# Rebuilding the opening of an eight-core convolution and two-layer FFN kernel: other load queues, staged TensorE fillers, and another order of the first weight slots

## What was changed

The small loads stay on SyncE's queue, and the length goes behind the zeros of `kern`; the index and the identity (split off from the other constants) go behind the slot loads 2 to 7. ScalarE issues the loads of `x_r` and slots 0 and 1, after it has a table load behind it and the parameters have landed. The write of `k_f` follows on SyncE's queue, the reads are four of 256 KB in place of five, and slots 2 to 7 wait for all reads to land. TensorE runs fillers of 512 columns of bf16 from the start, in stages that wait for steps of the making of K (6, 6, 5, 4), then 10 behind the making of K and 30 behind the landing of the write; those ahead of the first layer are 3 instead of 18. Slots 0 to 2 are shared between VectorE and ScalarE in another way, and the first gate product waits for half of the last head's split result.

```diff
@@ -50,9 +50,9 @@
 SCALED_AHEAD = 4
-BY_ACT = 2
-SCALED_FIRST = 4
-EARLY = 4
+BY_ACT = 1
+HALVES_BY_ACT = (0, BY_ACT + 1)
+EARLY = 2
@@ -63,11 +63,12 @@
 EXPM1_0, EXPM1_1, EXPM1_2 = 4.381072049742467, (-1.1496966701076692, 15.246086502983456), (5.322075110613886, 15.330670839335289)
-TOEPLITZ = [(0, slice(0, L // 2)), (0, slice(L // 2, L))] + [(h, slice(0, L)) for h in range(1, HPC)]
+TOEPLITZ = [(h, slice(0, L)) for h in range(HPC)]
 LAST_ROWS = [(t, slice(i * L // 2, (i + 1) * L // 2)) for t in range(TB) for i in range(2)]
 HRING = 4
 LATE = NC1 - HRING
-BUSY_KERNEL, BUSY_MASK, BUSY_TAIL, BUSY_STEP = 38, 18, 11, 3
+BUSY_RATES, BUSY_H, BUSY_THETA, BUSY_TABLES = 6, 6, 5, 4
+BUSY_WRITE, BUSY_READ, BUSY_MASK, BUSY_TAIL, BUSY_STEP = 10, 30, 3, 11, 3
...
@@ -272,18 +274,13 @@
             sp.dma_start(par_sb[:], par).then_inc(in_par, 16)
-            sp.dma_start(con[:], const).then_inc(in_con, 16)
+            sp.dma_start(con[:, 0:C_ID], const[:, 0:C_ID]).then_inc(in_con, 16)
+            sp.dma_start(drow[:], d_row).then_inc(in_d, 16)
             sp.dma_start(scale0[:].rearrange("p f c -> p (f c)"),
                          bass.AP(tensor=sc0.tensor, offset=0, ap=[[0, P], [1, NC0 * 3 * KB]])).then_inc(in_sc, 16)
-            load_slot(0)
-            sp.dma_start(drow[:], d_row).then_inc(in_d, 16)
-            sp.dma_start(x_r[:], x_rev).then_inc(in_xr, 16)
-            sp.dma_start(len_i[:], bass.AP(tensor=length.tensor, offset=0, ap=[[0, P], [1, BATCH]])).then_inc(in_len, 16)
-            sp.dma_start(idx_i[:], bass.AP(tensor=index.tensor, offset=0, ap=[[0, P], [1, BATCH]])).then_inc(in_idx, 16)
-            for n in range(1, EARLY):
-                load_slot(n)
             sp.wait_ge(consts_set, 1)
             sp.dma_start(kern[:, 0:P - 1], zeros[:]).then_inc(kern_zero, 16)
+            sp.dma_start(len_i[:], bass.AP(tensor=length.tensor, offset=0, ap=[[0, P], [1, BATCH]])).then_inc(in_len, 16)
@@ -292,9 +289,13 @@
                                                       ap=[[1, P], [1, at.stop - at.start]])).then_inc(in_t[i], 16)
+            for i in range(len(TOEPLITZ)):
+                sp.wait_ge(in_t[i], 16)
             for n in range(EARLY, RING):
                 load_slot(n)
             sp.dma_start(x_n[:], x_nat).then_inc(in_xn, 16)
+            sp.dma_start(idx_i[:], bass.AP(tensor=index.tensor, offset=0, ap=[[0, P], [1, BATCH]])).then_inc(in_idx, 16)
+            sp.dma_start(con[:, C_ID:NCONST], const[:, C_ID:NCONST]).then_inc(in_id, 16)
             for n in range(RING, SLOT_1 + 5):
...
@@ -321,6 +324,9 @@
             pool.tensor_tensor(den[:], den[:], a_square[:], ALU.add).then_inc(pool_chain, 1)
+            pool.wait_ge(in_d, 16)
+            pool.wait_ge(lag0_zero, 1)
+            pool.tensor_copy(dm[:, :, 0], drow[:]).then_inc(lag0_ready, 1)
             pool.wait_ge(pool_chain, 3)
@@ -357,8 +363,19 @@
+            def keep_busy_early(n):
+                for i in range(n):
+                    pe.matmul(IDLE[:], junk[:, 0, 0:P], junk[:, 0], start=True, stop=True)
             pk = PK[0:NA, 0:HPC * NB].rearrange("a (h b) -> a h b", b=NB)
+            pe.wait_ge(filler_set, 1)
+            keep_busy_early(BUSY_RATES)
+            pe.wait_ge(rates_ready, 1)
+            keep_busy_early(BUSY_H)
+            pe.wait_ge(h_ready, 1)
+            keep_busy_early(BUSY_THETA)
+            pe.wait_ge(theta_ready, 1)
+            keep_busy_early(BUSY_TABLES)
             pe.wait_ge(lag0_ready, 1)
@@ -367,8 +384,9 @@
-            pe.wait_ge(xr_hi, 1)
-            keep_busy(IDLE, BUSY_KERNEL)
+            keep_busy_early(BUSY_WRITE)
+            pe.wait_ge(kern_in, 16)
+            keep_busy_early(BUSY_READ)
@@ -390,10 +408,12 @@
-            def gate_up(n, c, mv_hi, mv_lo):
+            def gate_up(n, c, mv_hi, mv_lo, halves=None):
                 for w in range(2):
                     for k in range(KB):
+                        if halves is not None and w == 0 and k % (KB // 2) == 0:
+                            pe.wait_ge(halves, k // (KB // 2) + 1)
                         at = block(w * KB + k)
@@ -412,12 +432,11 @@
             keep_busy(IDLE, BUSY_MASK)
-            pe.wait_ge(y_split, HPC)
             for c in range(NC0):
                 pe.wait_ge(w_lo_done[0], c + 1)
                 if c >= 2:
                     pe.wait_ge(mul_done, c - 1)
-                gate_up(c, c, y_hi, y_lo).then_inc(gu_done, 1)
+                gate_up(c, c, y_hi, y_lo, y_split if c == 0 else None).then_inc(gu_done, 1)
                 if 2 <= c < NC0 - 2:
...
@@ -570,17 +590,25 @@
                 if n < SLOT_A:
-                    if part or n < BY_ACT:
+                    if part:
                         act.wait_ge(w_dn_scaled, n + 1)
                     else:
-                        if n == BY_ACT + 1:
-                            act.wait_ge(w_half_scaled, 1)
-                        act.wait_ge(w_scaled, 2 * (n - BY_ACT + 1) - (n > BY_ACT))
+                        if n in HALVES_BY_ACT:
+                            act.wait_ge(w_half_scaled, HALVES_BY_ACT.index(n) + 1)
+                        act.wait_ge(w_scaled, 2 * (n + 1) - sum(m <= n for m in HALVES_BY_ACT))
                 act.activation(high(n, cols), raw(n, cols), ACT.Copy).then_inc(w_hi_done[part], 1)
             gate_up_blocks, down_blocks = range(2 * KB), range(2 * KB, 3 * KB)
-            act.wait_ge(in_sc, 16)
+            def early_slot(n):
+                act.dma_start(w_raw[:, n, 0:sum(PARTS[n])], source(n)).then_inc(in_w[n], 16)
+
+            act.wait_ge(consts_set, 2)
+            act.activation(warm[:], epsb[:], ACT.Sin)
+            act.wait_ge(in_par, 16)
+            act.dma_start(x_r[:], x_rev).then_inc(in_xr, 16)
+            for n in range(EARLY):
+                early_slot(n)
             act.wait_ge(turns_ready, 1)
@@ -593,21 +621,20 @@
             last.then_inc(theta_linear, 1)
-            loaded(0)
-            scaled_part(0, gate_up_blocks[:SCALED_FIRST])
             act.wait_ge(theta_ready, 1)
             act.activation(trig[:], theta[:], ACT.Sin, scale=TWO_PI).then_inc(trig_ready, 1)
             act.wait_ge(in_xr, 16)
             act.activation(a_hi[:], x_r[:], ACT.Copy).then_inc(xr_hi, 1)
-            scaled_part(0, gate_up_blocks[SCALED_FIRST:])
+            act.wait_ge(in_sc, 16)
+            loaded(0)
+            scaled_part(0, gate_up_blocks[KB:]).then_inc(w_half_scaled, 1)
+            high_part(0, 0)
             scaled_part(0, down_blocks).then_inc(w_dn_scaled, 1)
-            high_part(0, 0)
             high_part(0, 1)
-            loaded(1)
-            scaled_part(1, gate_up_blocks)
-            act.wait_ge(consts_set, 2)
             act.activation(warm[:], epsb[:], ACT.Silu)
-            for i, (h, at) in enumerate(TOEPLITZ):
+
+            def toeplitz_high(i):
+                h, at = TOEPLITZ[i]
                 act.wait_ge(in_t[i], 16)
@@ -615,18 +642,15 @@
-            mask_high(0)
-            scaled_part(1, down_blocks).then_inc(w_dn_scaled, 1)
-            mask_high(1)
-            mask_high(2)
-            high_part(1, 0)
-            high_part(1, 1)
-            loaded(2)
-            scaled_part(2, down_blocks).then_inc(w_dn_scaled, 1)
-            high_part(2, 0)
-            high_part(2, 1)
+            loaded(BY_ACT)
+            high_part(BY_ACT, 0)
+            for i in range(HPC):
+                toeplitz_high(i)
+            for h in range(HPC - 1):
+                mask_high(h)
             loaded(BY_ACT + 1)
             scaled_part(BY_ACT + 1, gate_up_blocks[KB:]).then_inc(w_half_scaled, 1)
+            high_part(BY_ACT + 1, 0)
...
@@ -839,10 +863,6 @@
-            dve.wait_ge(in_d, 16)
-            dve.wait_ge(consts_set, 2)
-            step(dve.memset(onehot[:, 0:1], 1.0))
-            dve.tensor_copy(dm[:, :, 0], drow[:]).then_inc(lag0_ready, 1)
             after(n_1)
@@ -905,67 +925,69 @@
                                      op0=ALU.mult, op1=ALU.mult).then_inc(tables_ready, 1)
+            dve.wait_ge(pk_done, 1)
+            dve.tensor_copy(k_f[:], PK[0:NA, 0:HPC * NB].rearrange("a (h b) -> a h b", b=NB)).then_inc(kf_ready, 1)
+            dve.wait_ge(in_sc, 16)
+            scale_half(0, 0)
+            dve.wait_ge(xr_hi, 1)
+            dve.tensor_tensor(a_lo[:], x_r[:], a_hi[:].bitcast(F32), ALU.subtract).then_inc(xr_lo, 1)
+            scale_half(BY_ACT, 0)
+            scale_half(BY_ACT, 1)
+
             dve.wait_ge(in_len, 16)
             n_len = step(dve.tensor_copy(len_f[:], len_i[:]))
-
-            dve.wait_ge(in_idx, 16)
-            after(step(dve.tensor_copy(idx_f[:], idx_i[:])))
-            for r in range(RB):
-                dve.tensor_scalar(lmask[:, r], idx_f[:], con[:, C_EXP + r:C_EXP + r + 1], 0.5,
-                                  ALU.is_equal, ALU.mult).then_inc(lmask_set, 1)
-            dve.wait_ge(pk_done, 1)
-            dve.tensor_copy(k_f[:], PK[0:NA, 0:HPC * NB].rearrange("a (h b) -> a h b", b=NB)).then_inc(kf_ready, 1)
```

(96 more changed lines are left out.)

## What the kernel has to compute

```python
def opening(u, log_dt, C, log_A_real, A_imag, D, length):
    dt = exp(log_dt); A = -exp(log_A_real) + 1j * A_imag
    Ct = (C[..., 0] + 1j * C[..., 1]) * (exp(A * dt) - 1) / A
    K = 2 * einsum('hn,hnl->hl', Ct, exp((A * dt)[:, :, None] * arange(L))).real
    y = irfft(rfft(u, 2 * L) * rfft(K, 2 * L))[..., :L] + u * D[:, None]
    return y * (arange(L) < length)

def layer0(x, w1, w3, w2):            # weights times their block scales
    return (silu(x @ w1.T) * (x @ w3.T)) @ w2.T

x = x + layer0(opening(x, ...), w1, w3, w2)
x = x + last(layer1(x, ...), W, b)    # low-rank gated FFN, then x + gelu(quantised product + b)
```

## Where the time went without the edit

| what | core 1 (slowest) | core 0 |
|---|---|---|
| time, median of 3 runs (196.07 to 197.82) | 196.9 us | |
| span of the profiled execution | 193.7 us | 180.2 us |
| mean granted TensorE clock | 0.950 | 1.000 |
| granted clock, 25 to 30 / 30 to 40 / 40 to 45 us | 0.74 / 0.50 / 0.55 | 1.00 / 1.00 / 1.00 |
| VectorE idle until drow landed | 4.15 us, to 10.77 us | |
| K copied to `k_f` begins | 18.70 us | |
| first high part of a Toeplitz block begins | 30.47 us | 22.73 us |
| one product of 256 columns in the first layer | 0.12 us | |

### One profiled run, no edit

One profiled execution on the slowest core, in us unless ns is written; L12 is line 12 of the kernel. 1 busy time (PEld: TensorE's weight loads), 2 busy tenths in 40 slices (PEclk: granted clock), 3 DMA queues, 4 the chain that ended last, 5 costly groups with the idle time before them and its releaser, 6 DMA issues.

```text
span 193.7 us, 3771 instructions; the slowest of 8 cores (180.2 to 193.7 us)
## 1 busy us (share of the span) xinstructions
PE 164.8 (85%) x1270; PEld 159.5 (82%) x1270; DVE 127.4 (66%) x263; ACT 113.9 (59%) x239; POOL 3.9 (2%) x21
## 2 busy tenths in 40 slices
PE   0014904999999999999999999999999999999991
PEld 0004904999999999999999999999999999998871
DVE  3377802639899999897357896669666648314583
ACT  0388703565998778888545586551556873505361
POOL 1122000000000000000000000000000000000000
PEclk9999985559999999999999999999999999999997
DMA  2836648990026544475968999166343000000002
GB/s 27 180 138 222 247 23 204 366 374 12 3 63 203 217 167 169 162 273 215 299 184 300 332 397 394 57 238 221 110 167 108 0 3 0 0 2 3 0 0 110
DMA packets 6300, 29.99 MB, mean 155 GB/s; under 512 B 1162, under 2 KB 1674, under 8 KB 4618
## 3 DMA queue, kind: packets, MB, share of 16 engines
q1 hardware_dynamic: 6282, 29.76, 45.5%
HBM read 29.22 MB, written 0.53 MB: 154 GB/s over the span
## 4 chain that ended last, share of the span: by engine, by line
PE 77%; DMA 13%; SPq 2%; DVE 2%; issue 2%; ACT 1%; DVEq 0%; ACTq 0%
PE bank L351 23%; PE bank L352 23%; PE bank L353 23%; DMA idx_i<-index 6%; PE bank L383 5%; DMA t_raw<-kern 4%; DMA kern<-k_f 3%; PE bank L358 2%; SPq L281 1%; ACT v_f L711 0%; PE bank L527 0%; SPq L280 0%; ACT y_b L715 0%; ACT junk L697 0%; DVE am L1070 0%
## 5 line engine op out<-in xcount | busy, mean ns | idle before, releaser
L784 DVE TENSOR_TENSOR w_low<-w_raw,w_high 128x1024 fp32r<-128x1024 f32 (+3 forms) x54 | 59.4, 1117 | 12.7 <-ACT w_high L579 12.2
L579 ACT ACTIVATE w_high<-w_raw 128x1024 fp32r<-128x1024 f32 (+3 forms) x54 | 50.8, 968 | 6.4 <-PE bank L353 5.2
L352 PE MATMUL bank<-y_lo,w_high 128*128 128x256 f32 x112 | 31.3, 280 | 0.0
L353 PE MATMUL bank<-y_hi,w_low 128*128 128x256 f32 x112 | 31.3, 280 | 0.0
L351 PE MATMUL bank<-y_hi,w_high 128*128 128x256 f32 x112 | 31.3, 280 | 0.0
L351 PE MATMUL bank<-a_hi,w_high 128*128 128x256 f32 x104 | 29.2, 280 | 0.0
L353 PE MATMUL bank<-a_hi,w_low 128*128 128x256 f32 x104 | 29.1, 280 | 0.0
L352 PE MATMUL bank<-a_lo,w_high 128*128 128x256 f32 x104 | 29.1, 280 | 0.0
L562 ACT ACTIVATE w_raw<-w_raw,scale 128x128 f32<-128x128 f32 x76 | 23.9, 387 | 0.0
L637 ACT ACTIVATE h_hi<-act_f 128x256 fp32r<-128x256 f32 x25 | 10.3, 412 | 20.7 <-DVE act_f L972 20.7
L352 PE MATMUL bank<-h_lo,w_high 128*128 128x256 f32 x78 | 21.8, 280 | 0.0
(11 more groups left out here) (168 smaller groups left out, 304.9 us busy)
## 6 DMA issues: line engine op xcount, KB each, us to landing
w_raw<-w SPq DMA_DIRECT2D x11, 1152.0 KB, 6.8
w_raw<-w SPq DMA_DIRECT2D x14, 768.0 KB, 8.5
w_raw<-wa SPq DMA_DIRECT2D x1, 1024.0 KB, 6.1
w_t<-wq SPq DMA_DIRECT2D x1, 1024.0 KB, 10.6
t_raw<-kern SPq DMA_DIRECT2D x3, 256.0 KB, 7.4
x_r<-x_rev SPq DMA_DIRECT2D x1, 512.0 KB, 8.5
x_n<-x_nat SPq DMA_DIRECT2D x1, 512.0 KB, 13.4
w_raw<-wbd SPq DMA_DIRECT2D x1, 512.0 KB, 3.2
```

The costliest lines, as they stand in the source:

```text
L352: pe.matmul(out_ap, st_hi, mv_lo, start=False, stop=False, skip_group_check=True)
L353: return pe.matmul(out_ap, st_lo, mv_hi, start=False, stop=stop, skip_group_check=True)
L579: act.activation(high(n, cols), raw(n, cols), ACT.Copy).then_inc(w_hi_done[part], 1)
L784: dve.tensor_tensor(low(n, cols), raw(n, cols), high(n, cols).bitcast(F32), ALU.subtract).then_inc(w_lo_done[part], 1)
```

## Forecast, written ahead of the run

Bound by a serial opening chain on the slowest core: K 14.5, write 17.5, fillers 24.5, convolution and mask 31.3 us; plus 148.3 gives span 179.5, plus 3.2 gives 182.7. Likeliest 183 us, range 178 to 190.

## On the chip

Faster: a run takes 7.6% less time than it did.

The changed kernel takes 182.11 us (median of 4 runs, 180.64 to 182.53) against 197.16 us before (4 runs, 196.07 to 197.82). The ratio is 0.924, with a 95% interval of 0.917 to 0.931: 15.0 us faster. 182.7 was summed up and 183 forecast.

The account below looks back on a forecast made before the run.

Parts of the forecast that it names:

- The opening is a serial chain, and only the start of the first gate product counts: Opening on the slowest core: serial chain, not TensorE throughput; later stages alike, first gate product from 45.61 to 31.3 us.
- A small index load ends the wait ahead of the write: Ahead of the kernel's write: a small index load ends the wait; the change takes index and length off that path.
- K is ready 4.15 us sooner, at 14.5, since VectorE no longer waits for drow: Making of K, core 1: without the 4.15 us wait for drow, the kernel is ready near 14.5 us instead of 18.7.
- the scales land sooner: Loads for the making of K: drow and the scales are no longer queued among bulk; no separate size given.
- The write takes 3 us alone: Write of the convolution kernel: about 3 us alone, as on core 0, instead of 5.67, ending at 17.5 us.
- Thirty fillers hold TensorE 7 us, to 24.5: Behind the write: thirty fillers at 0.23 us each, 7 us together, about as long as core 1's first read, to 24.5.
- The convolution at full clock and the last mask, 6.7 us: Convolution: 5.24 us at full clock against 9.57 at half, then some 1.5 us for the last mask, to 31.3 us.
- 148.3 us from the first gate product to the end, and 3.2 us from span to time: Rest of the kernel: adding 148.3 us gives a span near 179.5; the timed median lies 3.2 above the profiled span.
- Late slots may stall the first layer: First layer: slots 2 and 3 load only behind the reads, with VectorE and ScalarE full; a little allowed for it.
- The other side: the clock falls between the staged fillers, and the first layer starts at 44 us: Opening: half clock makes fillers 14 us, convolution 9.6, mask 2.5; with 5 us stalls about 200 us; chance of slower 0.03.

## Looking back

### Why the prediction held, and where a step of it failed

The main cause of the 15 us (197.16 to 182.11) is twofold: the convolution kernel K is back from memory sooner, and TensorE's clock no longer falls ahead of the convolution. Each half was measured by itself. Core 1 was the slowest core of the profiled execution before, core 4 that of the changed kernel.

About 9 us come with the loads: with the change's loads and all else of it but the old fillers, the kernel took 187.86 us (ratio 0.953). On its slowest core the reads of K were issued 8.15 us sooner than on core 1 before (24.79 to 16.64): K was copied 4.75 us sooner, and its write took 2.26 us instead of 5.67. The write is faster since less bulk lies ahead of it: with four weight slots loaded early instead of two, the changed kernel took 189.70 us, and the write 6.0 us instead of 1.9. Which part of the change makes K itself earlier was not tried alone. A smaller part of the 9 us is the new order of the masks and the first gate product's wait for half of the last split: at full clock, the first convolution product to the first gate product took 6.8 to 6.9 us in the changed kernel, and 7.48 to 8.14 us with the old loads and the new fillers.

The other 5 to 6 us are the clock: with the old loads but the new fillers the kernel took 192.21 us (ratio 0.973), and the changed kernel without the fillers behind K took 187.96 us, its convolution at a granted clock of 0.50.

Point by point:

- *The opening is a serial chain, and only the start of the first gate product counts.* Held: 45.61 to 31.63 us on the slowest cores, for which 31.3 had been summed.
- *A small index load ends the wait ahead of the write.* This step was wrong as a price. The chain of waits showed 12.44 us of it on core 1 before, but TensorE's products for K ended at 18.37 us there, and K was copied at 18.70: the index, used by 18.06, cost at most a third of a us. On cores 0, 3, 4 and 7 TensorE, not the index or the length, ended the wait for the copy. A chain names the releaser that came last, not how much sooner the next one had been ready. The index is not harmless, though: with drow (16 bytes that VectorE waited for) loaded first and nothing else changed, it held the copy of K on the slowest core until 18.57 us, 1.4 us behind the products.
- *K is ready 4.15 us sooner, at 14.5, since VectorE no longer waits for drow.* The time was near (copied at 14.89 us on core 4, 13.5 to 13.7 on the other seven), the reason incomplete: with drow loaded first and nothing else changed, K was copied at 15.4 to 18.6 us and the kernel took 197.30 us, since ScalarE waited for the scales until 7.0 to 8.8 us, and on three cores the index or the length held the copy. Nor do the scales land sooner, which the prediction expected of a queue without bulk: 6.5 to 7.8 us in the changed kernel, 6.3 to 8.0 before. The change has ScalarE make the sines before it waits for them and load the sine table early (at 1.83 us): its first sine begins at 6.1 to 7.0 us instead of 7.8 to 9.4. What that is worth alone was not tried.
- *The write takes 3 us alone.* It took 1.9 us on core 4, and 1.5 to 2.3 over the cores up to the issue of the reads. Mis-sized by 1 us, to the good.
- *Thirty fillers hold TensorE 7 us, to 24.5.* The size held at full clock: on core 0 the 29 recorded took 6.42 us, 0.22 each. On core 4 the convolution came at 24.77, near the 24.5, but by luck: its 40 fillers began at half clock, and the ten ahead of the landing were still running when the write had landed. The fillers have a price of their own: on six of the eight cores the first block was split 0.3 to 2.2 us before TensorE was free for it.
- *The convolution at full clock and the last mask, 6.7 us.* Measured 6.86 us.
- *148.3 us from the first gate product to the end, and 3.2 us from span to time.* Measured were 149.4 and 1.5 us. The 3.2 set the median of the timed runs against the span of one execution. In all seven profiled executions whose own time is known, time and span differ by 1.5 to 1.6 us (182.53 and 181.0; 187.94 and 186.4; 192.33 and 190.8; 197.6 and 196.1, for four of them). By that I estimate some 195.2 us for the profiled execution of before, less than any of its four timed runs (196.07 to 197.82). The two misses nearly cancelled, so that the sum came within 0.6 us of the measured time is partly luck.
- *Late slots may stall the first layer.* Hardly: on cores 2 and 3 TensorE was idle for 0.2 and 0.45 us between 35 and 40 us. The stretch from the first to the last gate product of the first layer grew from 53.2 us on core 1 before to 53.8 us on core 4, and the one from there to the first low-rank product of the second layer from 17.2 to 18.2 us; the cause of the latter was not tried.
- *The other side: the clock falls between the staged fillers, and the first layer starts at 44 us.* The fall happened on one core in the profiled execution, whose first gate product came 2.2 to 3.0 us behind those of the others, not 13: fillers that follow on each other from 14.72 us brought the clock back at 18.0, while K was still being read. The core's parameters had landed 2.54 us after their issue instead of 1.64 on core 0, and TensorE paused 1.71 and 1.74 us between the first stages, where core 0 paused 0.83 and 0.48, and core 3, which kept its clock, 0.89 and 1.74.

### What to carry to other kernels

A short chain of small transfers (compute, write, read back) should be planned as a whole: what stands in its way is bulk that was issued earlier, and taking away one wait (drow loaded first: no gain) can buy nothing while others run beside it (here the scales and the index). If TensorE must idle through such a chain, the fillers have to last until the data of the slowest core lands, and should be tied to an event of that chain (the landing of the write) rather than be one run that starts when its operands are there. The metric is that of the slowest core: look for what makes the cores differ.

### What the runs showed of the hardware

The write of 8 KB took 1.5 to 2.3 us, up to the reads issued behind it, with two weight slots (768 KB each) loaded ahead of it, and 3.3 to 6.8 us with four, although the bulk was on ScalarE's queue and the write on SyncE's: here another issuing queue did not keep them apart, and less bulk ahead did. The Trainium skill, "DMA: Bandwidth & Descriptors", section "Issuing engines are not separate DMA queues", says that DMAs started by different engines run on the same 16 DMA engines and interleave; these two runs agree.

The granted clock reads 1.00 from the start of every profile, but in the changed kernel the first six fillers took 2.72 us, 0.45 each, on every core, and later ones at 1.00 took 0.22: TensorE began at the lower pace although the row says 1.00. The Trainium skill, "TensorE: Matmul & The Clock Gate", section "What's actually happening", says that "the default state is throttled, and activity releases the throttle"; the pace of the first fillers agrees with that, the column of the clock does not show it.

In the kernel with the old loads and the new fillers, which also has 3 fillers instead of 18 ahead of the first layer, TensorE was idle for 1.80 us ahead of the first gate product on core 0, and the granted clock was 0.50 from 41.6 to 45.0 us, the products at 0.21 us each instead of 0.12. On the other seven cores it was idle for 1.34 us there, and the clock stayed. In the changed kernel, where the first gate product waits for half of the last split only, the same three fillers left 0.71 us idle, and the clock stayed. Whether 18 fillers would have kept the clock on core 0 was not tried.
